# Two mixture-of-experts blocks: first products in full float32 against five products of rounded float32 parts

**Trace summary.** One profiled execution on the slowest core, in us unless ns is written; L12 is line 12 of the kernel. 1 busy time (PEld: TensorE's weight loads), 2 busy tenths in 40 slices (PEclk: granted clock), 3 DMA queues, 4 the chain that ended last, 5 costly groups with the idle time before them and its releaser, 6 DMA issues. The chain is left out here.

```text
span 1972.7 us, 31316 instructions
## 1 busy us (share of the span) xinstructions
PE 1681.4 (85%) x10783; PEld 1457.6 (74%) x10784; DVE 1131.5 (57%) x2031; ACT 948.7 (48%) x1567; POOL 330.2 (17%) x456
## 2 busy tenths in 40 slices
PE   5886279999438999999989999999999898659994
PEld 5756246666237998989989989889899897637773
DVE  4347622232457868777678678687786784432222
ACT  1112012222046776766857857757768675212220
POOL 1200144445210100001001001010010010123331
PEclk9986579999769999999999999999999998569997
DMA  3206101111531011001011110110010100701114
GB/s 98 96 1 149 53 30 42 44 42 42 114 105 50 10 34 39 17 26 41 17 28 45 34 40 10 34 39 18 26 40 17 27 14 18 237 27 32 32 33 106
DMA packets 64752, 93.87 MB, mean 48 GB/s; under 512 B 17411, under 2 KB 51925, under 8 KB 64238
## 3 DMA queue, kind: packets, MB, share of 16 engines
q1 hardware_dynamic: 55934, 74.35, 13.2%
q0 software_dynamic: 8688, 17.80, 3.1%
HBM read 70.92 MB, written 21.06 MB: 47 GB/s over the span
## 5 line engine op out<-in xcount | busy, mean ns | idle before, releaser
L2269 DVE TENSOR_TENSOR a_Plo<-a_PT,a_Phi 125x756 fp32r<-125x756 f32 x288 | 282.1, 979 | 72.5 <-ACT a_PT L2021 71.4
L2021 ACT ACTIVATE a_Phi<-a_S 125x756 fp32r<-125x756 f32 x288 | 231.4, 803 | 153.6 <-PE a_O L1813 127.2
L2159 DVE TENSOR_REDUCE a_nmx<-a_M 125x1 f32<-125x752 f32 x248 | 232.8, 939 | 104.2 <-PE a_M L1688 102.9
L918 PE MATMUL m_psG<-m_w,m_xgT 96*128 (+1 forms) x680 | 246.5, 506 | 5.5 <-ACT m_xgT L996 2.8
L1508 POOL TENSOR_TENSOR a_qlo<-a_work,a_qhi 127x750 fp32r<-127x750 f32 x48 | 79.2, 1659 | 985.1 <-PE a_S L1794 511.1
L2021 ACT ACTIVATE a_PT<-a_S 125x756 f32<-125x756 f32 x288 | 230.2, 799 | 0.0
L918 PEld LDWEIGHTS m_psG<-m_w,m_xgT 96*128 96x128 f32 (+1 forms) x680 | 125.4, 194 | 89.6 <-issue 23.9
L1794 PE MATMUL a_S<-a_qhi,a_khi 128*125 128x378 f32 x576 | 152.6, 346 | 15.0 <-DMA a_qhi<-a_mrow 7.9
L1806 PE MATMUL a_O<-a_Phi,a_vhi 125*128 125x378 f32 x576 | 150.3, 342 | 1.4 <-issue 1.1
L1813 PE MATMUL a_O<-a_Plo,a_vhi 125*128 125x378 f32 x576 | 147.5, 337 | 0.4 <-DVE a_Plo L2269 0.2
L1794 PE MATMUL a_S<-a_qhi,a_klo 128*125 128x378 f32 x576 | 147.0, 336 | 0.0
(11 more groups left out here) (361 smaller groups left out, 3019.7 us busy)
## 6 DMA issues: line engine op xcount, KB each, us to landing
m_w<-in_m_w SPq DMA_DIRECT2D x24, 576.0 KB, 12.9
a_qhi<-a_rdens SPq DMA_DIRECT2D x48, 187.5 KB, 3.3
a_wkv<-a_w4k SPq DMA_DIRECT2D x8, 768.0 KB, 4.9
a_wq<-a_w4q SPq DMA_DIRECT2D x8, 768.0 KB, 6.5
a_wkv<-a_w4v SPq DMA_DIRECT2D x8, 768.0 KB, 5.8
a_qhi<-a_mrow SPq DMA_DIRECT2D x288, 0.5 KB
m_got<-m_Y SPq DMA_DIRECT2D x8, 504.0 KB
m_w<-in_m_w SPq DMA_DIRECT2D x8, 288.0 KB, 14.6
```

Of the source, the lines that this page charges most:

```text
L918: last = nc.tensor.matmul(psG[buf][:, g, 0:half], xgT[0:kr, buf, k, :], w1[0:kr, bass.ds(e, 1), k, g * half:(g + 1) * half].rearrange("d o ...
L2021: last = nc.scalar.activation(to[:, wd % 2, :].rearrange("p (a l) -> p a l", a=2), psS[wd % 2][0:P, :, 0:HP], ACT.Exp, scale=SCALE)
L2159: v.tensor_reduce(nmx[:, u % 2, c:c + 1], bank[0:P, :, 0:376], AX.XY, ALU.max, negate=True).then_inc(sg["max_ready"], 1)
L2269: v.tensor_tensor(Plo[:, wd % 2, :], PT[:, wd % 2, :], Phi[:, wd % 2, :].bitcast(F32), ALU.subtract).then_inc(sg["exp_rest"], 1)
```

**Old kernel.**

| | before |
|---|---|
| median of 3 runs | 1984.16 us (1982.27 to 1985.26) |
| the profiled execution: its own time, span | 1974.42 us, 1972.7 us |
| mean granted clock of TensorE | 0.92 |
| PE busy | 1681.4 us, 85% |
| DVE busy | 1131.5 us, 57% |
| ACT busy | 948.7 us, 48% |
| POOL busy | 330.2 us, 17% |
| start of the first block, of the second | 166 us, 1686 us |

**Reference program.**

```python
# first block: 8 experts, two chosen for each token, width 384
logits = xf @ router_w.T
probs = softmax(logits); sel = one_hot(top_k(probs, 2)).sum(1); comb_w = probs * sel
g = einsum('td,efd->tef', xf, gate_w)
u = einsum('td,efd->tef', xf, up_w)
h = silu(g) * u * comb_w[:, :, None]
y = einsum('tef,edf->td', h, down_w)
# second block: 8 experts, one chosen for each token, width 768
routes = argmax(softmax(xt @ Ws + bs)); prob_max = max(softmax(xt @ Ws + bs))
h = gelu(einsum('td,edf->etf', xt, W1) + b1[:, None, :], approximate=False)
y = einsum('etf,efd->etd', h, W2) + b2[:, None, :]
out = take_along_axis(y, routes[None, :, None], axis=0)[0] * prob_max[:, None]
```

**Modification.** The first products no longer multiply float32 by float32. Tokens and weights are each split into a part rounded to `fp32r` and the rest, and each half of the columns becomes five `fp32r` products that accumulate in one PSUM bank: over the first 128 rows high x high, high x rest and rest x high, and two over the other 64 rows with two parts of the tokens stacked on 128 partitions. ScalarE rounds and VectorE subtracts, for the weights in place at the start of each block and for the tokens on every tile. The biases of the second block change place: the first is carried, in two parts, in otherwise zero rows of the weights; the second is added by VectorE when it takes the result out of PSUM, from a copy of it on all partitions. The weights of the second products are loaded after the tokens have been stored. Some tables share memory with others (`lane1`, `xg`, `y` with the normalised tokens; `tile0`, `tile1` with `xT`), which adds a wait for the stored tokens before `lane1` is written.

```diff
+FIRST = ((0, 0), (0, 1), (1, 0), (2, 2), (2, 3))
+BHI, BLO = 64, 96
...
-        kx = 96 if cfg.gated else 97
-        w1 = sb("w1", [kx, NE, 2, cfg.cols])
+        w1 = sb("w1", [128, NE, 4, cfg.cols], F32R)
         w2 = sb("w2", [128, NE, cfg.kc, E])
         wr = sb("wr", [96, 2, NE])
         row = sb("row", [P, E if cfg.gated else NE])
-        b2 = None if cfg.gated else sb("b2", [1, NE, E])
-        n = sb("n", [P, NT, E])
-        xn = sb("xn", [P, NT, E]) if cfg.gated else n
-        got = [xn if cfg.gated else sb("got0", [P, NT, E]), sb("got1", [P, NT, E]) if top == 2 else None]
+        b2 = None if cfg.gated else sb("b2", [128, NE, E])
+        n = sb("n", [P, NT, E]) if cfg.gated else None
+        with ExitStack() as late:
+            lane1 = late.enter_context(nc.sbuf_tensor(f"{name}_lane1", [P, top, NT, SLOT], BF16))
+            xg = late.enter_context(nc.sbuf_tensor(f"{name}_xg", [SLOT, RING, E], F32))
+            y = late.enter_context(nc.sbuf_tensor(f"{name}_y", [SLOT, RING, E], F32))
+        xn = sb("xn", [P, NT, E])
+        if not cfg.gated:
+            n = xn
+        got = [xn, n]
...
+            if not cfg.gated:
+                sp.dma_start(bias_lo[:].bitcast(F32), A[f"{name}_b1"]).then_inc(s_wb, 16)
             for e in range(NE):
-                sp.dma_start(w1[0:96, e], A[f"{name}_w1"][:, e]).then_inc(s_w, 16)
-                sp.dma_start(w2[:, e], A[f"{name}_w2"][:, e]).then_inc(s_w, 16)
-            if not cfg.gated:
-                sp.dma_start(w1[96:97, :, 1, :], A[f"{name}_b1"]).then_inc(s_w, 16)
-                sp.dma_start(b2[:], A[f"{name}_b2"]).then_inc(s_w, 16)
+                sp.dma_start(w1[:, e, 1, :].bitcast(F32), A[f"{name}_w1"][0:128, e]).then_inc(s_w1[e], 16)
+                sp.dma_start(w1[0:64, e, 3, :].bitcast(F32), A[f"{name}_w1"][128:E, e]).then_inc(s_w1[e], 16)
             for b in range(B):
                 sp.wait_ge(s_xn if cfg.gated else s_n, CH * (b + 1))
                 for ps in ROW_PARTS:
                     sp.dma_start(X[b * L:(b + 1) * L, :].rearrange("(c p) e -> p c e", p=P)[ps],
                                  xn[ps, b * CH:(b + 1) * CH, :]).then_inc(s_X, 16)
+            for e in range(NE):
+                sp.dma_start(w2[:, e], A[f"{name}_w2"][:, e]).then_inc(s_w, 16)
+            if not cfg.gated:
+                sp.dma_start(b2[:].rearrange("p x e -> p (x e)"), A[f"{name}_b2"].partition_broadcast(128)
+                             ).then_inc(s_w, 16)
+                sp.wait_ge(s_z, 3)
+                sp.wait_ge(s_wb, 18)
+                for row_, part in ((BHI, bias_hi), (BLO, bias_lo)):
+                    sp.dma_start(w1[row_:row_ + 1, :, 3, :].bitcast(F32), part[:].bitcast(F32)).then_inc(s_w, 16)
...
+            pool.wait_ge(s_cst, 1)
+            if not cfg.gated:
+                pool.memset(xB[64:128].bitcast(F32), 1.0)
+            pool.memset(w1[64:128, :, 3, :].bitcast(F32), 0.0).then_inc(s_z, 1)
+            pool.wait_ge(s_z, 3)
...
             def to_columns(buf):
-                for k in range(2):
-                    last = nc.tensor.transpose(psX[0:96, k * SLOT:(k + 1) * SLOT], xg[:, buf, 96 * k:96 * k + 96],
-                                               ident[:])
+                nc.tensor.transpose(psX[:, 0:SLOT], xg[:, buf, 0:128], ident[:])
+                last = nc.tensor.transpose(psX[0:64, SLOT:2 * SLOT], xg[:, buf, 128:E], ident[:])
                 last.then_inc(s_xt, 1)
             def first_products(buf, e):
                 half = cfg.cols // 2
                 for g in range(2):
-                    for k in range(2):
-                        kr = 96 if k == 0 else kx
-                        last = nc.tensor.matmul(psG[buf][:, g, 0:half], xgT[0:kr, buf, k, :],
-                                                w1[0:kr, bass.ds(e, 1), k, g * half:(g + 1) * half].rearrange(
+                    for x, (m, k) in enumerate(FIRST):
+                        tokens, rows_ = xT[:, buf, m, :], 128
+                        if k == 3 and not cfg.gated:
+                            tokens, rows_ = xB[0:BLO + 1, buf, :], BLO + 1
+                        last = nc.tensor.matmul(psG[buf][:, g, 0:half], tokens,
+                                                w1[0:rows_, bass.ds(e, 1), k, g * half:(g + 1) * half].rearrange(
                                                     "d o f -> d (o f)"),
-                                                start=(k == 0), stop=(k == 1))
-                last.then_inc(s_gu, 1)
+                                                start=(x == 0), stop=(x == len(FIRST) - 1))
+                    last.then_inc(s_gu, 1)
             pe.wait_ge(s_eid, 1)
-            pe.wait_ge(s_w, 16 * (2 * NE + (0 if cfg.gated else 2)))
+            pe.wait_ge(s_w, 16 * (NE + (0 if cfg.gated else 3)))
+            pe.wait_ge(s_wl, NE)
+            pe.wait_ge(s_z, 3)
...
                     for k in range(cfg.kc):
                         last = nc.tensor.matmul(psY[:, 0:E], hidT[:, k * 128:(k + 1) * 128],
                                                 w2[:, bass.ds(here, 1), k, :].rearrange("f o e -> f (o e)"),
-                                                start=(k == 0), stop=(cfg.gated and k == cfg.kc - 1))
-                    if not cfg.gated:
-                        last = nc.tensor.matmul(psY[:, 0:E], ones[0:1, 0:128],
-                                                b2[:, bass.ds(here, 1), :].rearrange("f o e -> f (o e)"),
-                                                start=False, stop=True)
+                                                start=(k == 0), stop=(k == cfg.kc - 1))
                     last.then_inc(s_c, 1)
...
+            def round_weights(e):
+                act.wait_ge(s_w1[e], 32)
+                nc.scalar.activation(w1[:, e, 0, :], w1[:, e, 1, :].bitcast(F32), ACT.Copy)
+                nc.scalar.activation(w1[64:128, e, 2, :], w1[0:64, e, 3, :].bitcast(F32), ACT.Copy)
+                nc.scalar.activation(w1[0:64, e, 2, :], w1[0:64, e, 3, :].bitcast(F32), ACT.Copy).then_inc(s_wh, 1)
+            if not cfg.gated:
+                act.wait_ge(s_wb, 16)
+                nc.scalar.activation(bias_hi[:], bias_lo[:].bitcast(F32), ACT.Copy).then_inc(s_wb, 1)
             for t in range(NT):
                 act.wait_ge(s_rt, t + 1)
                 if t >= RING:
                     act.wait_ge(s_lg, t - RING + 1)
                 nc.scalar.activation(xnT[:, t % RING, :, :].rearrange("d k p -> d (k p)"),
                                      psG[t % 2][0:96, t // 2 % 2, 0:2 * P], ACT.Copy).then_inc(s_rc, 1)
+                if t % 3 == 2:
+                    round_weights(t // 3)
...
             def columns(buf):
-                nc.scalar.activation(xgT[0:96, buf, :, :].rearrange("d k p -> d (k p)"), psX[0:96, 0:2 * SLOT],
-                                     ACT.Copy).then_inc(s_xc, 1)
-
-            if not cfg.gated:
-                act.wait_ge(s_z, 2)
+                nc.scalar.activation(xT[:, buf, 0, :], psX[:, 0:SLOT], ACT.Copy)
+                if not cfg.gated:
+                    nc.scalar.activation(xB[0:64, buf, :], psX[0:64, SLOT:2 * SLOT], ACT.Copy)
+                nc.scalar.activation(xT[0:64, buf, 2, :], psX[0:64, SLOT:2 * SLOT], ACT.Copy).then_inc(s_xh, 1)
             for j in range(2):
                 act.wait_ge(s_xt, j + 1)
                 columns(j)
@@ -1005,11 +1044,12 @@
             def turn(i, count, ahead):
                 for j in range(count):
-                    act.wait_ge(s_gu, RING * i + (j + 1))
                     if cfg.gated:
+                        act.wait_ge(s_gu, 2 * RING * i + (2 * j + 1))
                         act.wait_ge(s_h, RING * i + (j + 1))
                         nc.scalar.activation(act_g[:], psG[j % 2][:, 0, 0:384], ACT.Silu).then_inc(s_sg, 1)
...
+            def rest_of_weights(e):
+                dve.wait_ge(s_wh, e + 1)
+                v.tensor_tensor(w1[:, e, 1, :], w1[:, e, 1, :].bitcast(F32), w1[:, e, 0, :].bitcast(F32), ALU.subtract)
+                v.tensor_tensor(w1[0:64, e, 3, :], w1[0:64, e, 3, :].bitcast(F32), w1[0:64, e, 2, :].bitcast(F32),
+                                ALU.subtract).then_inc(s_wl, 1)
+            soon = 5 if cfg.gated else NE
+            for e in range(soon):
+                rest_of_weights(e)
+            if cfg.gated:
+                link(v.tensor_tensor(h[:], h[:], n[:], ALU.add))
+            else:
+                dve.wait_ge(s_wb, 17)
+                v.tensor_tensor(bias_lo[:], bias_lo[:].bitcast(F32), bias_hi[:].bitcast(F32), ALU.subtract).then_inc(s_wb, 1)
...
+            dve.wait_ge(s_X, 16 * len(ROW_PARTS) * B)
             for k in range(top):
                 v.tensor_tensor(lane1[:, k], iotl[:].unsqueeze(1).broadcast_to([P, NT, SLOT]),
...
+            for e in range(soon, NE):
+                rest_of_weights(e)
...
+            def rest_of_tokens(i, j):
+                dve.wait_ge(s_xh, RING * i + (j + 1))
```

(68 more changed lines are left out.)

**Outcome.** New time over old: 0.9547, so faster.

The changed kernel takes 1891.0 us (median, 1886.4 to 1896.6) against 1983.2 us: ratio 0.9547, 95% interval 0.9518 to 0.9575, so 92 us less.

What follows compares the result with a forecast made beforehand. The prediction took TensorE to bound both expert loops. First products (-44 us) and the bias (-16) gave about -60, block starts +13, together -47 us: 1937 us, range 1918 to 1958.

Steps and rivals of the forecast that it cites:

- The main cause: First products in both expert loops: ten products of rounded parts take 2.07 us against 2.59, saving 44 us over 85 tiles.
- Both loops are bound by TensorE: Both expert loops: TensorE sets the tile time, 4.61 us in the first block and about 6.07 us in the second.
- the earlier SiLU: First block's loop: SiLU can start after the first half, keeping the shorter loop bound by TensorE; no time given.
- The bias on VectorE: Second block's loop: TensorE loses the bias product, 0.52 us a tile over 31 tiles, saving 16 us.
- The start of the blocks: Start of each block: most weight splitting hides behind the wait for logits; 8 us added in the second, 5 in the first.
- The rival: Block starts: splitting hides nowhere, 35 us each, 70 us against 60 saved, ending near 1994 us; chance of slower 0.06.

**Why the prediction was right in sign and too small.**

**The main cause, right in kind, mis-sized.** The first products were to be the gain, and they are the main cause of the 92 us: ten products of rounded parts take 1.75 us where four full float32 products took 2.59 us, on 85 tiles 85 x 0.84 = 71 us. With the float32 products put back alone, all the splitting kept, the kernel took 1953 us, 65 us more than the changed kernel with its 1891; some of the 71 us went to the table loads told below, which cost more in the shorter tiles. The prediction put this term at 44 us, 0.52 a tile. The failed step is the subtraction of 2.07 us, for ten products of the same shape in the attention stage, from 2.59 us for today's four: the first is a merged row of the timeline, the second a piece of the chain of waits. The same eight records of before read 2.84 us in the timeline, as its row ends with the tail of the last product, and 2.59 us in the chain, where the next product begins. Timeline against timeline, 2.84 - 2.07 = 0.77 us, would have said 65 us. So that one term fell short by 27 us, while the whole forecast missed by 46; with it right the forecast would still have been 1910 us, 19 us too slow.

**"Both loops are bound by TensorE", wrong for the first block.** There TensorE also waited in each tile: products, SiLU, multiplication and transposes of the result formed a ring, and the second products with the next tile's transposes did not quite cover SiLU and multiplication. The busy share hid it (49.3 of 50 us), since a busy engine on the page includes modelled tails. The trace of before shows the wait of 0.23 us for `hid` ahead of its transposes, and the starts show what it cost: in one steady tile of before, 0.36 us passed ahead of these transposes and 0.59 us between them and the next products, against 0.21 and 0.25 us after, so 0.49 us a tile, 54 x 0.49 = 26 us. The prediction named the earlier SiLU, but only as something that keeps the loop bound by TensorE, and gave it no time. With SiLU alone made to wait for both halves again, the first block's loop grew by 33 us and the kernel took 1928.5 us. Four kernels show the two parts side by side, as a steady tile (one without a table load) and as the mean of all tiles:

| first block, us a tile | SiLU after both halves | SiLU after the first half |
|---|---|---|
| full float32 products, steady; mean | 4.60; 4.68 (before) | 4.10; 4.29 |
| products of rounded parts, steady; mean | 3.84; 4.22 | 3.29; 3.60 (after) |

In the steady tiles the parts add up: the early SiLU alone gives 0.50 us, the products alone 0.76, both 1.31. In the means they look as if they needed each other (0.39, 0.46, both 1.08), but the other three kernels also have a table load on the path that the kernel before has not. The first block's loop fell by 59.5 us: about 54 x 0.83 = 45 us of products and 26 us of waits, less some 14 us of table loads, and about 3 us since the products of its second tile ran at a granted clock of 0.50 before (5.42 us in the timeline) and 1.00 after (2.02 us). In the second block, where 1.95 us of second products cover GELU, the means nearly add up: 6.01 us before, 5.50 with full products and no bias row, 5.25 with short products and the bias row, 4.68 with both.

**The bias on VectorE, right in size, in part by luck.** Forecast 16 us; with the bias product put back on TensorE a tile of the second block took 5.25 us against 4.68, 17 us in its loop. A steady tile gained more, 0.68 us instead of the 0.52 of the product itself, and a table load that had been covered came onto the path and took a part back.

**The start of the blocks, too dear.** Forecast +13 us (8 in the second block, 5 in the first), measured +5.1 and -1.4. That most of the splitting hides was right, and so was the reason for what remains in the second block: the chain runs through ScalarE's last three roundings (0.84 us each) and VectorE's last subtractions (0.94 us each), and the logits are read 40.6 us after the block's start (1678.08 - 1637.45) instead of 36.9. Without the splitting of the weights the two starts were 5.0 us shorter, of which some 3 us were left at the ends of the loops. In the first block the step that failed was leaving out the move of the residual addition. It had run on VectorE beside GpSimd's copy of the first gather's row numbers, and that copy took 4.97 us; after the move it takes 0.19 us. With the addition alone put back, in one run, the copy took 4.97 us and the first products came 4.5 us later. The Trainium skill states the mechanism in "SBUF — State Buffer", section "Who interferes with whom": a VectorE instruction with two SBUF inputs contends with a GpSimd instruction that reads SBUF, and the port pair that they share is an exclusive lock. The trace agrees: the addition took 4.96 us, and the copy, which began 0.04 us after it, 4.97.

**What took some of it back.** ScalarE loads its table of functions once in each turn of four tiles, before and after (13 loads in the first block's loop, 7 in the second's). Before, the load ran ahead of the wait for the products (in the shadow of them); after, it follows the wait, and TensorE stops: in the first block such a tile took 4.41 us (358.04 to 362.45) against 3.29, in the second 4.97 against 4.58. Over 13 and 7 turns that is about 13 x 1.1 + 7 x 0.4 = 17 us, which the prediction did not have. One load takes 1.28 us; the Trainium skill has 1283 ns in "ScalarE: Activation LUTs", section "What ACT_TABLE_LOAD costs", and the trace agrees. Why the load changed its place was not tried.

**The rival**, that the splitting hides nowhere and costs 35 us a block, did not come about: of some 70 us of added work the run without the splitting of the weights shows 5 us at the two starts and 3 us on the path.

**The sum.** Products 71, early SiLU 26, bias 31 x 0.68 = 21, clock of one tile 3, table loads -17, starts -4: 100 us, where the two blocks got 96 us shorter in the traces (59.5 + 40.3 + 1.4 - 5.1). The sum puts each part at its steady tile and is an estimate; the 4 us too many belong to the second block's loop (44 against 40.3). The runs that undo one part alone gave 65 us for the products, 38 us for the early SiLU and 23 us for the bias.

**What to carry to other kernels.**

Subtract two durations only if they come from the same view, better still the starts of the same instruction in two tiles; here a merged row of pipelined products contained a tail of about a quarter of a microsecond (2.84 us against 2.59, 2.01 against 1.75). Look for a ring of engines before calling a loop bound by one of them: its sign is a later start behind a wait, even where the engine counts as busy. When parts of a change seem to need each other, compare steady tiles first: here an event that comes once in four tiles made the means look so. When a long VectorE instruction on two SBUF operands is moved, see what GpSimd reads at that moment.

**What the runs showed of the hardware that was not expected.**

The same attention code took 1033.6 us in one trace and 1043.0 to 1054.7 us in six others, and the granted clock goes with it. The trace of before, of after, and of the run with the residual addition put back, by stretch (busy us of each engine, granted clock, DMA share, GB/s):

```profile
618.00:1652.00 1034.00, 992.87 (x7355) 933.02 (x7353) 767.75 (x1109) 741.11 (x1174) 75.93 (x46) 0.99 0.10 29
```

```profile
560.00:1603.00 1043.00, 1006.19 (x7353) 947.80 (x7351) 767.51 (x1108) 740.64 (x1173) 76.00 (x46) 0.98 0.09 28
```

```profile
566.50:1621.20 1054.70, 1011.18 (x7353) 951.35 (x7351) 767.56 (x1108) 741.32 (x1174) 75.92 (x46) 0.97 0.09 28
```

The number of instructions and the busy time of VectorE and ScalarE are the same; the clock is 0.99, 0.98 and 0.97. So differences of 10 us between two single traces of this kernel need not come from an edit, and the loops were compared tile by tile. What lowers the granted clock in one execution more than in another stays open.
